# Causal attention and a ternary feed-forward net: keys and queries kept on chip unsplit, split per group by GpSimd, first group placed during the projections

## The chip, the cores and the metric

One NeuronCore of one Trainium2 chip. The metric is the device time of one execution in microseconds (us); a lower time is better. Engines are named TensorE (PE in the profile), VectorE (DVE), ScalarE (ACT), GpSimd (POOL) and SyncE (SP, which here only issues DMAs).

## The reference

The input x is [2, 2048, 256] in float32. `_ln` is a layer norm without weights.

```
h = _ln(x)
k, q, v = split(h @ W_kqv, 3)                  # 16 heads of 16
score = q.k / sqrt(256) + m[head] * (key_pos - query_pos)
attn = softmax(where(causal, score, -inf)) @ v
x = x + _ln(attn)
f = silu(lin(_ln(x), w1)) * lin(_ln(x), w2)     # 256 -> 1024, ternary weights with a scale per output
f = gelu(lin(f, h1)); f = gelu(lin(f, h2))      # 1024 -> 1024
x = x + _ln(lin(f, w3))                         # 1024 -> 256
```

## The kernel before

**Precision.** TensorE's fast float32 format (F32R) keeps fewer bits than float32. So a value is split into a high part (a copy rounded to F32R) and a low part (the value less the high part), and a product becomes three: high by high, high by low, low by high. ScalarE makes the high parts, VectorE the low ones.

**Stage 1, projections** (`stage_projections`, lines 104 to 385). Eight blocks of 512 tokens, in pairs of buffers u = 0, 1. For a block, VectorE finds mean and variance (`layernorm_stats`), GpSimd the inverse deviation (`inverse_deviation`), VectorE normalises (line 258), TensorE transposes (line 352), ScalarE and VectorE split the result into `xh` and `xl` (lines 321, 265). TensorE then forms four chunks of keys and queries (line 362, 24 matmuls of 512 columns), the transposes of the next block, and the values (line 374, 24 matmuls of 256 columns). ScalarE and VectorE split keys and queries into `kqh` and `kql` (lines 327, 269); ScalarE copies the values to `vt` (line 334). SyncE stores all of it in DRAM: eight DMAs to `kst` and `qst` and one to `vs` per block (lines 199, 203). It waits until a block's stores have landed (line 205) and only then lets the buffer be used again: `out_free` (line 206), for which ScalarE waits ahead of its first key copy (line 324) and VectorE ahead of its first subtraction (line 276). GpSimd's queue loads x (lines 223, 231). The loads of group 0 for stage 2 stand on SyncE's queue between the stores of the last blocks (lines 211, 214, 215). A barrier ends the stage.

**Stage 2, attention** (`stage_attention`, lines 501 to 743). The 16 heads of two batches are 8 groups of 4 heads. A group's tiles `ks` and `qs` (two tiles each, two heads a tile) hold per head 48 rows of split keys or queries (keys: high, high, low; queries: high, low, high), 8 rows of ramps against slopes, which give the distance term, and in `qs` two cut rows, which subtract the row maximum. They are double-buffered: `n % 2` picks `ks`, `qs`, `vg` or `att_ks`, `att_qs`, `att_vg`. A group has 40 steps (i, j): 512 queries of tile i against 128 keys j. `attention_schedule` (line 468) writes one order for all engines. In each step it has four maxima for 20 steps later (`LEAD`): TensorE multiplies into one of three `ring` banks (line 702, with line 705 for the mask), VectorE reduces the bank (line 639). It has four scores (lines 675, 678), two exponentials on ScalarE (line 612) and the values of the step before (line 690). The first 20 steps' maxima stand ahead of all scores (a lead-in), and a group's maxima begin at step 20 of the group before. Events `cut` (four a group, one per tile i) take the row maxima through TensorE and VectorE, and SyncE places them in `qs` by eight DMAs of 2 KB (line 581), having waited for those of the cut before (line 576). In group n the cuts of its own tiles 2 and 3 stand at steps 4 and 20, those of the next group's tiles 0 and 1 at steps 24 and 32. The scores of a tile wait for its cut (line 737): tile 2 at step 12, tile 3 at step 24. The event `load` for the next group stands at step 2 (line 489): SyncE waits until the group before has let go of the buffer (line 570), then issues 16 DMAs of keys, queries and slopes and one of values (lines 70 to 73 and 78). The first maxima of a group wait for all of it (line 723).

Beside this GpSimd checks whether the ternary weights are exact in F32R (`find_inexact`, line 780): 22 pieces of 128 x 1024, each loaded after the one before is done and passed through six operations (lines 795 to 810). The result picks the number of passes in stages 3 and 4.

**Stages 3 and 4** are the feed-forward net; the change does not touch their work.

The wait that sets the order in stage 1, and the order of a load in stage 2:

```python
205  sp.wait_ge(stored[u], 16 * STORES * (b * QB // 2 + ii + 1))
206  sp.sem_inc(out_free, 1)
...
324  act.wait_ge(out_free, g + 1)
...
489  if s == 2 and n + 1 < GROUPS:
490      out.append(("load", n + 1, None))
...
723  pe.wait_ge(loaded[n % 2], load_count(n))
```

Of the kernel before, what the change touches and what calls it, by code (L numbers as in the profile page):

```python
# [45 lines left out]
LOADS = 4 * GH + 1  # L46
STORES = 2 * 2 * DC + 1
# [6 lines left out]
CHECK_STEPS = 6  # L54
HUGE = 2.0 ** 100


def load_ramp(eng, env, u):

    for h in range(GH):  # L60
        row = HALF * (h % 2) + R_MIX
        eng.dma_start(env["ks"][u][h // 2][row:row + 2 * QB + 2, :].bitcast(F32), env["ramp_r"][:, :].bitcast(F32)).then_inc(env["ramp_set"][u], 16)


def load_heads(eng, env, n, u, heads):

    kst, qst, loaded = env["kst"], env["qst"], env["loaded"][u]
    for h in heads:
        k, q, base = env["ks"][u][h // 2], env["qs"][u][h // 2], HALF * (h % 2)
        eng.dma_start(k[base:base + HD, :].bitcast(F32), kst[n * GH + h, 0:HD, :]).then_inc(loaded, 16)  # L70
        eng.dma_start(k[base + HD:base + R_MIX, :].bitcast(F32), kst[n * GH + h, :, :]).then_inc(loaded, 16)
        eng.dma_start(q[base:base + HD, :].bitcast(F32), qst[n * GH + h, HD:2 * HD, :]).then_inc(loaded, 16)
        eng.dma_start(q[base + HD:base + R_CUT, :].bitcast(F32), qst[n * GH + h, :, :]).then_inc(loaded, 16)
# [30 lines left out]
def stage_projections(nc, env):  # L104

    consts, kst, qst, vs = env["consts"], env["kst"], env["qst"], env["vs"]
    x, w_kqv, m = env["x"], env["w_kqv"], env["m"]
    with ExitStack() as ctx:
# [10 lines left out]
        sel = consts[:, P:P + 8]  # L119
        w_raw = sb("w_raw", [P, DC, 3 * D])  # L120
# [16 lines left out]
        kqh = [sb(f"kqh{u}", [P, 2 * DC, TB], F32R) for u in range(2)]  # L137
        kql = [sb(f"kql{u}", [P, 2 * DC, TB], F32R) for u in range(2)]
        vt = [sb(f"vt{u}", [P, HG, NT, GH, VW]) for u in range(2)]
# [4 lines left out]
        ramp = sb("ramp", [2 * QB + 2, S])  # L144
        rank_raw = sb("rank_raw", [P, 2, P])
# [3 lines left out]
        ramp_done = sem("ramp_done")  # L149
        x_in = [sem(f"x_in{u}") for u in range(2)]  # L150
        w_hi_done = sem("w_hi_done")
# [10 lines left out]
        kqh_done = sem("kqh_done")  # L162
        kql_done = sem("kql_done")
# [3 lines left out]
        out_free = sem("out_free")  # L167
# [5 lines left out]
        @block.sync  # L173
        def _(sp):
            sp.dma_start(consts[:, :], env["consts_in"]).then_inc(w_in, 16)
            sp.dma_start(w_raw[:, :, :], w_kqv.rearrange("(c p) n -> p c n", p=P)).then_inc(w_in, 16)
            sp.dma_start(m_col[:, :], m.rearrange("h a b -> h (a b)").unsqueeze(1).broadcast_to([H, 8, 1])).then_inc(w_in, 16)
            sp.dma_start(ramp[:, :], env["ramp_in"]).then_inc(ramp_in, 16)
            sp.dma_start(rank_raw[:, :, :], env["rank_in"]).then_inc(rank_in, 16)
            sp.sem_inc(out_free, 2)  # L180
            sp.wait_ge(ramp_done, 1)
            load_ramp(sp, env, 0)
            sp.wait_ge(m_done, 5)
            for b in range(B):
                sp.dma_start(qst[b * H:(b + 1) * H, 2 * HD:, :],
                             m_wide[:, :, :].rearrange("p i q -> p (i q)").bitcast(F32)).then_inc(m_out, 16)

            def store_blocks(b, ii, last=False):

                for u in range(2):  # L190
                    g = QB * b + 2 * ii + u
                    sp.wait_ge(kql_done, 2 * DC * g + 4 * DC)
                    cols = bass.ds(ii * 2 * TB + u * TB, TB)
                    for c in range(DC):
                        heads = slice(b * H + c * (P // HD), b * H + (c + 1) * (P // HD))
                        for stack, src in ((kst, (kqh, kql)), (qst, (kql, kqh))):
                            chunk = c if stack is kst else DC + c
                            for k, part in enumerate(src):
                                sp.dma_start(stack[heads, k * HD:(k + 1) * HD, cols],
                                             part[u][:, chunk, :].bitcast(F32)).then_inc(stored[u], 16)  # L200
                    sp.wait_ge(v_done, 2 * g + 4)
                    dst = vs[b * HG:(b + 1) * HG, bass.ds(ii * 2 + u, 1)].rearrange("h q p t c -> p (q h) (t c)")
                    sp.dma_start(dst, vt[u][:, :, :, :, :].rearrange("p h t g c -> p h (t g c)")).then_inc(stored[u], 16)
                    if not last:
                        sp.wait_ge(stored[u], 16 * STORES * (b * QB // 2 + ii + 1))
                        sp.sem_inc(out_free, 1)

            with sp.Fori(0, QB // 2) as ii:
                store_blocks(0, ii)
            sp.wait_ge(m_out, 16 * B)  # L210
            load_heads(sp, env, 0, 0, range(GH // 2))
            with sp.Fori(0, QB // 2 - 1) as ii:
                store_blocks(1, ii)
            load_heads(sp, env, 0, 0, range(GH // 2, GH))
            load_values(sp, env, 0, 0)
            store_blocks(1, QB // 2 - 1, last=True)

        @block.gpsimd
        def _(pool):
            nc.gpsimd.memset(env["eps"][:, :], EPS)  # L220
            nc.gpsimd.memset(env["neg_half"][:, :], -0.5).then_inc(half_done, 1)
            for u in range(2):
                pool.dma_start(xs[u][:, :, :], x_blocks[u]).then_inc(x_in[u], 16)
            pool.wait_ge(half_done, 1)

            def one(g, u, load):
                pool.wait_ge(stats, STATS * g + STATS)
                inverse_deviation(nc, pool, mv[u], tmp[u], rs[u], env, rstd, 2 * g)
                if load:
# [3 lines left out]
            with pool.Fori(0, BLOCKS // 2 - 1) as r:  # L233
                for u in range(2):
                    one(2 * r + u, u, True)
            for u in range(2):
                one(BLOCKS - 2 + u, u, False)

        @block.vector
        def _(dve):  # L240
# [7 lines left out]
            dve.sem_inc(xl_done, DC)  # L248
            dve.sem_inc(kql_done, 2 * DC)
            def find_stats(g, u):  # L250

                dve.wait_ge(x_in[u], 8 * (g - u) + 16)
                layernorm_stats(nc, dve, lambda t: xs[u][:, t, :], st[u], mv[u], stats, STATS * g)

            def normalise(g, u):
                dve.wait_ge(rstd, 2 * g + 2)
                for t in range(NT):
# [4 lines left out]
            def x_lo(g, u):  # L262
                for c in range(DC):
                    dve.wait_ge(xh_done, DC * g + c + 1)
                    nc.vector.tensor_tensor(xl[u][:, c, :], ps_x[c][:, :], xh[u][:, c, :].bitcast(F32), ALU.subtract).then_inc(xl_done, 1)

            def kq_lo(g, u, c):
                dve.wait_ge(kqh_done, 2 * DC * g + c + 1)
                nc.vector.scalar_tensor_tensor(kql[u][:, c, :], ps_kq[c][:, :], 1.0 if c < DC else SCORE_SCALE,
                                               kqh[u][:, c, :].bitcast(F32), ALU.mult, ALU.subtract).then_inc(kql_done, 1)  # L270

            def body(g, u, more):

                if more:
                    find_stats(g + 1, 1 - u)
                dve.wait_ge(out_free, g + 1)
                kq_lo(g, u, 0)
                if more:
                    normalise(g + 1, 1 - u)
                for c in range(1, 2 * DC):  # L280
                    kq_lo(g, u, c)
                if more:
                    x_lo(g + 1, 1 - u)

            find_stats(0, 0)
# [3 lines left out]
            normalise(0, 0)  # L289
            x_lo(0, 0)  # L290
            dve.wait_ge(ramp_in, 16)
            nc.vector.tensor_copy(env["ramp_r"][:, :], ramp[:, :]).then_inc(ramp_done, 1)
# [12 lines left out]
            with dve.Fori(0, BLOCKS // 2 - 1) as r:  # L305
                for u in range(2):
                    body(2 * r + u, u, True)
            body(BLOCKS - 2, 0, True)
            body(BLOCKS - 1, 1, False)

        @block.scalar
        def _(act):
# [5 lines left out]
            def x_hi(g, u):  # L318
                for c in range(DC):
                    act.wait_ge(x_t, DC * g + c + 1)  # L320
                    nc.scalar.activation(xh[u][:, c, :], ps_x[c][:, :], ACT.Copy).then_inc(xh_done, 1)

            def body(g, u, more):
                act.wait_ge(out_free, g + 1)
                for c in range(2 * DC):
                    act.wait_ge(kq_ps, 2 * DC * g + c + 1)
                    nc.scalar.activation(kqh[u][:, c, :], ps_kq[c][:, :], ACT.Copy,
                                         scale=1.0 if c < DC else SCORE_SCALE).then_inc(kqh_done, 1)
                if more:
                    x_hi(g + 1, 1 - u)  # L330
                for v in range(2):
                    act.wait_ge(v_ps, 2 * g + v + 1)
                    for t in range(2):
                        last = nc.scalar.activation(vt[u][:, :, 2 * v + t, :, 0:HD],
# [3 lines left out]
            x_hi(0, 0)  # L338
            with act.Fori(0, BLOCKS // 2 - 1) as r:
# [6 lines left out]
        def _(pe):  # L346
# [8 lines left out]
            def body(g, u, more):  # L355
# [10 lines left out]
                if more:  # L366
                    turn(g + 1, 1 - u)
# [966 lines left out]
```

## Time and profile before

| | us |
|---|---|
| median of 3 runs | 1748.07 |
| lowest, highest of the runs | 1740.16, 1748.88 |
| time of the profiled execution | 1744.67 |
| its span in the trace | 1743.0 |
| stage 1 ends, first maxima of stage 2 | 176.9 |
| TensorE busy | 1597.3 (92%) |
| VectorE busy | 1104.5 (63%) |
| ScalarE busy | 884.6 (51%) |
| GpSimd busy | 372.1 (21%) |

The profile is of one execution. "Busy" is the time in which an engine works on instructions; matmuls are pipelined and overlap a little, so busy TensorE is not TensorE at its peak. The granted clock is the share of full speed that TensorE had. A wait names the engine that waited, the instruction it then began, and what released it. Line numbers are those of the kernel before.

### The profile page before, as it was taken

What the parts mean: (1) busy time and instruction counts of PE and PEld (TensorE: products, weight loads), DVE (VectorE), ACT (ScalarE), POOL (GpSimd) and SP (SyncE); (2) the same over time, 40 slices, a digit from 0 to 9 for tenths busy, and PEclk for the clock granted to TensorE, in tenths of its full rate; (3) what the DMA queues carried; (4) which work ended last, traced back from release to release, by engine and by line L of the source; (5) the groups of instructions that cost most, each with busy time, mean ns of one, the idle gap of its engine ahead of it and who ended that gap; (6) DMA issues with size and microseconds to landing.
All of it is one profiled execution on the core that took longest, in us unless ns stands there. A gap on an engine that the chain in (4) does not pass through costs nothing. (4 is left out here: it accounts for less than half of the span.)

```text
span 1743.0 us, 26807 instructions
## 1 busy us (share of the span) xinstructions
PE 1597.3 (92%) x9888; PEld 1063.1 (61%) x9888; DVE 1104.5 (63%) x2200; ACT 884.6 (51%) x1160; POOL 372.1 (21%) x234
## 2 busy tenths in 40 slices
PE   6553899999999999999999987999999979999997
PEld 5443654544445454454545435888888867888886
DVE  6331898989988898898989826444444325333443
ACT  3221057657675766667676775444444434333432
POOL 2000467567576753000000000000000000000000
PEclk9776589999999999999999999999999989999999
DMA  5556440511506042050500014111111324312111
GB/s 169 177 173 177 135 91 27 98 45 42 101 27 117 26 76 43 2 93 2 93 2 2 5 70 121 72 71 59 66 68 72 133 79 142 128 74 72 72 72 37
DMA packets 64291, 136.33 MB, mean 78 GB/s; under 512 B 5866, under 2 KB 42090, under 8 KB 57450
## 3 DMA queue, kind: packets, MB, share of 16 engines
q1 hardware_dynamic: 59876, 119.33, 24.6%
q0 software_dynamic: 4320, 15.73, 3.1%
q8 instruction: 60, 0.98, 0.2%
q14 instruction: 35, 0.29, 0.1%
HBM read 85.37 MB, written 48.50 MB: 77 GB/s over the span
## 5 line engine op out<-in xcount | busy, mean ns | idle before, releaser
L639 DVE TENSOR_REDUCE att_part_max<-att_ring 128x1 f32<-128x512 f32 (+3 forms) x1280 | 695.2, 602 | 81.1 <-PE att_ring L705 51.9
L612 ACT ACTIVATE att_probs<-att_ps_s 128x1024 f32<-128x1024 f32 (+3 forms) x640 | 544.3, 895 | 325.6 <-PE att_ps_s L678 185.6
L702 PE MATMUL att_ring<-ks,qs 56*128 56x512 f32 (+3 forms) x640 | 234.6, 483 | 28.7 <-DVE att_vg L624 26.9
L702 PE MATMUL att_ring<-att_ks,att_qs 56*128 56x512 f32 (+3 forms) x640 | 221.1, 448 | 0.3
L838 PE MATMUL fout_ps<-fout_ah,fout_h2h 128*128 128x512 f32 x512 | 201.4, 393 | 9.0 <-DVE fout_al L1186 8.8
L702 PEld LDWEIGHTS att_ring<-ks,qs 56*128 56x128 f32 x640 | 105.0, 199 | 165.1 <-DVE att_part_max L639 120.9
L838 PE MATMUL fin_ps<-fin_hh,fin_h1h 128*128 128x512 f32 x512 | 202.3, 395 | 3.0 <-DVE fin_hl L1016 3.0
L838 PE MATMUL fin_ps<-fin_hl,fin_h1h 128*128 128x512 f32 x512 | 201.0, 393 | 0.0
L838 PE MATMUL fout_ps<-fout_al,fout_h2h 128*128 128x512 f32 x512 | 200.8, 392 | 0.0
L702 PEld LDWEIGHTS att_ring<-att_ks,att_qs 56*128 56x128 f32 x640 | 94.0, 185 | 144.9 <-DVE att_part_max L639 129.6
L675 PE MATMUL att_ps_s<-att_qs,att_ks 58*128 58x512 f32 (+3 forms) x640 | 158.7, 407 | 9.0 <-DMA att_qs<-att_cut_lo 6.4
L675 PE MATMUL att_ps_s<-qs,ks 58*128 58x512 f32 (+3 forms) x640 | 160.2, 401 | 4.4 <-DMA qs<-att_cut_lo 4.2
L690 PE MATMUL att_ps_o<-att_probs,att_vg 128*32 128x512 f32 (+3 forms) x1280 | 152.3, 548 | 0.1
L690 PE MATMUL att_ps_o<-att_probs,vg 128*32 128x512 f32 (+3 forms) x1280 | 151.5, 546 | 0.0
L1193 DVE TENSOR_TENSOR fout_bl<-fout_hg,fout_bh 128x512 fp32r<-128x512 f32 x64 | 44.3, 692 | 147.9 <-ACT fout_bh L1164 147.9
L1022 DVE SCALAR_TENSOR_TENSOR fin_hf<-fin_ps,scales_sb,fin_gate 128x512 f32<-128x512 f32 x64 | 48.0, 750 | 138.6 <-ACT fin_gate L980 138.6
L1162 ACT ACTIVATE fout_hg<-fout_ps,scales_sb 128x512 f32<-128x512 f32 x64 | 44.1, 690 | 173.7 <-PE fout_ps L838 173.7
L990 ACT ACTIVATE fin_ho<-fin_ps,scales_sb 128x512 f32<-128x512 f32 x64 | 44.1, 689 | 155.9 <-PE fin_ps L838 130.4
L838 PEld LDWEIGHTS fout_ps<-fout_ah,fout_h2h 128*128 128x128 f32 x512 | 97.1, 190 | 31.1 <-DVE fout_al L1186 9.2
L838 PEld LDWEIGHTS fin_ps<-fin_hh,fin_h1h 128*128 128x128 f32 x512 | 97.2, 190 | 25.2 <-DVE fin_hl L1016 5.3
L838 PEld LDWEIGHTS fout_ps<-fout_al,fout_h2h 128*128 128x128 f32 x512 | 97.1, 190 | 19.9
L838 PEld LDWEIGHTS fin_ps<-fin_hl,fin_h1h 128*128 128x128 f32 x512 | 97.2, 190 | 19.8
(132 smaller groups left out, 2410.8 us busy)
## 6 DMA issues: line engine op xcount, KB each, us to landing
h<-fin_ho SPq DMA_DIRECT2D x16, 1024.0 KB, 3.8
att<-h SPq DMA_DIRECT2D x8, 2048.0 KB, 9.0
qs<-qst SPq DMA_DIRECT2D x16, 320.0 KB
att_qs<-qst SPq DMA_DIRECT2D x16, 320.0 KB
vs<-qkv_vt SPq DMA_DIRECT2D x8, 544.0 KB
kst<-qkv_kqh SPq DMA_DIRECT2D x16, 256.0 KB
kst<-qkv_kql SPq DMA_DIRECT2D x16, 256.0 KB
qst<-qkv_kql SPq DMA_DIRECT2D x16, 256.0 KB
```

The source lines that it names most:

```text
L612: nc.scalar.activation(probs[k % P_SLOTS][:, 2 * p:2 * p + 2, skip:TB], ps_s[p][:, :, skip:TB], ACT.Exp).then_inc(exp_done, 1)
L639: nc.vector.reduce_max(part_max[:, h, t, c:c + 1], bank[:, 0:max_width(t, c)], axis=AX.X).then_inc(ring_used, 1)
L675: last = nc.tensor.matmul(ps_s[p][:, e, skip:TB], ks[n % 2][p][rows, j * P:(j + 1) * P], qs[n % 2][p][rows, i * TB + skip:(i + 1) * TB], s ...
L690: last = nc.tensor.matmul(ps_o[OW * h:OW * (h + 1), skip:TB], vg[n % 2][:, col:col + OW], probs[k % P_SLOTS][:, h, skip:TB], start=(j == 0 ...
L702: last = nc.tensor.matmul(bank[:, 0:w], qs[n % 2][p][rows, t * P:(t + 1) * P], ks[n % 2][p][rows, c * TB:c * TB + w], start=True, stop=not ...
L838: last = nc.tensor.matmul(out, w[:, c, o * P:(o + 1) * P], xx[:, c, :], start=(n == 0), stop=(n == len(pairs) * chunks - 1))
L990: nc.scalar.activation(ho[:, o % HALFC, :], ps_2[o % 2][:, :], ACT.Gelu, scale=scales[:, 2, o:o + 1]).then_inc(gelu_done, 1)
L1022: nc.vector.scalar_tensor_tensor(hf[o % 2][:, :], ps_1[o % 2][:, 1, :], scales[:, 1, o:o + 1], gate[o % 2][:, :], ALU.mult, ALU.mult).then ...
L1162: nc.scalar.activation(hf[o % 2][:, :], ps_3[o % 4][:, :], ACT.Gelu, scale=scales[:, 3, o:o + 1]).then_inc(gelu_done, 1)
L1193: nc.vector.tensor_tensor(bl[:, o, :], hf[o % 2][:, :], bh[:, o, :].bitcast(F32), ALU.subtract).then_inc(bl_done, 1)
```

## The change

Keys and queries go from PSUM to tiles in SBUF in full float32 (`kq_early`, the unused second half of `att`, `kq_late`), by ScalarE alone. Nothing of them goes to DRAM. Group 0 is split in two halves of the sequence by ScalarE and VectorE inside stage 1, and SyncE places it there. Groups 1 to 7 are split by GpSimd in stage 2, between pieces of the weight check, and SyncE copies the parts from SBUF into `ks` and `qs`. The values still pass through DRAM; their stores are on GpSimd's queue, and x of block 0 is loaded by SyncE. The slopes go to DRAM once. The load stands at step 7 instead of 2; there are three probability buffers instead of four. The weight check has four operations a piece and fetches a piece ahead. The loops of stage 1 are written out.

```diff
-LOADS = 4 * GH + 1
-STORES = 2 * 2 * DC + 1
+LOADS = 7 * GH + 1
+LOADS_FIRST = 6 * GH
-CHECK_STEPS = 6
+CHECK_STEPS = 4
+def load_slopes(eng, env, n, u):
+    for h in range(GH):
+        q, row = env["qs"][u][h // 2], HALF * (h % 2) + R_MIX
+        eng.dma_start(q[row:row + 2 * QB, :].bitcast(F32), env["slopes"][n % HG * GH + h]).then_inc(env["loaded"][u], 16)
+def place_high(eng, env, n, u, r, hi, cols=slice(0, S)):
+    places = ((0, HD), (0, 2 * HD))[r]
+    for h in range(GH):
+        tile, base = (env["ks"], env["qs"])[r][u][h // 2], HALF * (h % 2)
+        for at in places:
+            eng.dma_start(tile[base + at:base + at + HD, cols].bitcast(F32), hi[head_rows(n, h), cols].bitcast(F32)).then_inc(env["loaded"][u], 16)
+def place_low(eng, env, n, u, r, cols=slice(0, S)):
+    b, c, _ = group_rows(n)
+    at = (2 * HD, HD)[r]
+    for h in range(GH):
+        tile, base = (env["ks"], env["qs"])[r][u][h // 2], HALF * (h % 2)
+        eng.dma_start(tile[base + at:base + at + HD, cols].bitcast(F32), env["kq"][b][c][r][head_rows(n, h), cols]).then_inc(env["loaded"][u], 16)
...
 stage 1, SyncE
+            for half in range(2):
+                cols = slice(half * S // 2, (half + 1) * S // 2)
+                for r in range(2):
+                    sp.wait_ge(first_hi_done, 2 * half + r + 1)
+                    place_high(sp, env, 0, 0, r, first_hi[r], cols)
+                    sp.wait_ge(first_lo_done, 2 * half + r + 1)
+                    place_low(sp, env, 0, 0, r, cols)
+            for u in range(2):
+                sp.wait_ge(stored[u], 16 * (QB // 2))
             load_values(sp, env, 0, 0)
...
 stage 1, GpSimd
+            def store_values(g):
+                b, i = divmod(g, QB)
+                pool.wait_ge(v_done, 2 * g + 4)
+                dst = vs[b * HG:(b + 1) * HG, i:i + 1].rearrange("h q p t c -> p (q h) (t c)")
+                pool.dma_start(dst, vt[g % 2][:, :, :, :, :].rearrange("p h t g c -> p h (t g c)")).then_inc(stored[g % 2], 16)
+            for g in range(BLOCKS):
+                u = g % 2
                 pool.wait_ge(stats, STATS * g + STATS)
                 inverse_deviation(nc, pool, mv[u], tmp[u], rs[u], env, rstd, 2 * g)
+                if g + 2 < BLOCKS:
                     pool.wait_ge(xn_done, g + 1)
                     pool.dma_start(xs[u][:, :, :], x_blocks[g + 2]).then_inc(x_in[u], 16)
+                if g >= 2:
+                    store_values(g - 2)
+            for g in range(BLOCKS - 2, BLOCKS):
+                store_values(g)
...
 stage 1, ScalarE
+            def keys_and_queries(g):
+                b, i = divmod(g, QB)
+                for n in range(2 * DC):
+                    act.wait_ge(kq_ps, 2 * DC * g + n + 1)
+                    r, c = divmod(n, DC)
+                    nc.scalar.activation(kq[b][c][r][:, i * TB:(i + 1) * TB], ps_kq[n][:, :], ACT.Copy,
+                                         scale=1.0 if r == 0 else SCORE_SCALE).then_inc(kq_done, 1)
+            def split_first(half):
+                _, _, rows = group_rows(0)
+                cols = slice(half * S // 2, (half + 1) * S // 2)
+                act.wait_ge(kq_done, DC * QB * (half + 1))
+                for r in range(2):
+                    nc.scalar.activation(first_hi[r][rows, cols], kq[0][0][r][rows, cols], ACT.Copy).then_inc(first_hi_done, 1)
+            x_hi(0)
+            for g in range(BLOCKS):
+                keys_and_queries(g)
+                if g + 1 < BLOCKS:
+                    x_hi(g + 1)
+                values(g)
+                if g == QB // 2 - 1 or g == QB - 1:
+                    split_first(g // (QB // 2))
...
-P_SLOTS = 4
+P_SLOTS = 3
+LOAD_STEP = 7
-        if s == 2 and n + 1 < GROUPS:
+        if s == LOAD_STEP and n + 1 < GROUPS:
...
 stage 2, SyncE, event load
-                    load_heads(sp, env, n, n % 2, range(GH))
+                    load_slopes(sp, env, n, n % 2)
                     load_values(sp, env, n, n % 2)
+                    for r in range(2):
+                        sp.wait_ge(split_done, 4 * (n - 1) + 2 * r + 1)
+                        place_high(sp, env, n, n % 2, r, split_hi(n, r))
+                        sp.wait_ge(split_done, 4 * (n - 1) + 2 * r + 2)
+                        place_low(sp, env, n, n % 2, r)
...
 stage 2, GpSimd
+            def split(n, pieces_done=0):
+                if n > 1:
+                    pool.wait_ge(checked, CHECK_STEPS * pieces_done + 1)
+                b, c, rows = group_rows(n)
+                if n > 1:
+                    pool.wait_ge(loaded[(n - 1) % 2], placed(n - 1))
+                for r in range(2):
+                    part, hi = env["kq"][b][c][r][rows, :], split_hi(n, r)[rows, :]
+                    if n == 1 and r == 1:
+                        pool.wait_ge(loaded[1], 16 * (4 * GH + 1))
+                    nc.gpsimd.tensor_copy(hi, part).then_inc(split_done, 1)
+                    pool.wait_ge(split_done, 4 * (n - 1) + 2 * r + 1)
+                    nc.gpsimd.tensor_tensor(part.bitcast(F32R), part, hi.bitcast(F32), ALU.subtract).then_inc(split_done, 1)
+                    pool.wait_ge(split_done, 4 * (n - 1) + 2 * r + 2)
+            split(1)
+            pool.wait_ge(loaded[1], 16 * LOADS)
+            nc.gpsimd.memset(exact, 0.0).then_inc(checked, 1)
+            for first, last, n in ((0, 4, 2), (4, 9, 3), (9, 14, 4), (14, 19, 5), (19, 22, 6), (22, 22, 7)):
+                find_inexact(nc, pool, env, pieces, first, last, raw_in, rest, exact, checked)
+                split(n, last)
...
 weight check, per piece
+        nc.gpsimd.tensor_copy(rest.bitcast(F32R), raw[n % 2]).then_inc(done, 1)
+        nc.gpsimd.tensor_tensor(rest, raw[n % 2], rest, ALU.subtract).then_inc(done, 1)
+        nc.gpsimd.tensor_scalar(rest, rest, 0.0, None, ALU.is_equal).then_inc(done, 1)
+        nc.gpsimd.tensor_tensor(exact, exact, rest, ALU.add).then_inc(done, 1)
```

## Rows read from the trace of the kernel before

**Rows 1.** The page, busy us, share of the span and instructions of each engine.
```profile
PE 1597.3 (92%) x9888; PEld 1063.1 (61%) x9888; DVE 1104.5 (63%) x2200; ACT 884.6 (51%) x1160; POOL 372.1 (21%) x234
```

**Rows 2.** Windows of stage 1: length, busy us (count) by engine, granted clock, DMA share, GB/s.
```profile
29.90:39.20 9.30, 9.30 (x58) 8.16 (x58) 6.84 (x19) 4.69 (x10) 2.02 (x3) 1.00 0.81 234
39.20:150.90 111.70, 67.53 (x331) 59.05 (x330) 36.09 (x93) 26.74 (x60) 8.49 (x13) 0.77 0.56 173
150.90:176.60 25.70, 0.00 (x0) 0.00 (x0) 0.11 (x2) 0.00 (x0) 0.00 (x0) 0.57 0.74 191
```

**Rows 3.** Waits, 0 to 178 us: waiter <- releaser: total us, times, longest.
```profile
ACT qkv_kqh L327 <- SPq L206: 59.5, 6, 16.0
...
PE att_ring L702 <- DVE att_vg L624: 26.9, 1, 26.9
```

**Rows 4.** Windows of one group of attention each, columns as in rows 2.
```profile
430.60:532.00 101.40, 100.64 (x791) 51.37 (x791) 91.29 (x181) 69.71 (x85) 71.95 (x34) 1.00 0.29 62
...
636.50:741.50 105.00, 102.07 (x792) 52.24 (x792) 91.33 (x181) 69.80 (x85) 16.54 (x8) 0.97 0.25 45
```

**Rows 5.** Who waited for line 581, attention (us, times); timeline, one such wait.
```profile
  PE att_ps_s L675: 10.6, 6
...
356.54 1.22 PE L675 MATMUL att_ps_s<-att_qs,att_ks 58*128 58x512 f32 x3 [2.44 <-DMA att_qs<-att_cut_lo]
```

**Rows 6.** Timeline of stage 1: start, duration; V copies of two blocks, first transposes.
```profile
26.32 1.09 PE L352 MATMUL qkv_ps_x<-consts,raw 128*128 128x128 f32 x8 [0.78 <-DVE raw L258]
...
30.28 0.66 ACT L334 ACTIVATE qkv_vt<-qkv_ps_v 128x256 f32<-128x256 f32 x2 [0.75 <-PE qkv_ps_v L374]
...
39.58 0.66 ACT L334 ACTIVATE qkv_vt<-qkv_ps_v 128x256 f32<-128x256 f32 x2 [0.75 <-PE qkv_ps_v L374]
```

**Rows 7.** DMA issues of the whole run: queue, count, KB each, median us to landing.
```profile
raw<-in_h POOLq DMA_DIRECT2D x8, 512.0 KB, 4.0
...
xs<-x SPq DMA_DIRECT2D x8, 512.0 KB, 4.3
...
xs<-in_x POOLq DMA_DIRECT2D x4, 512.0 KB, 7.2
```

**Rows 8.** Timeline of SyncE's queue, the ramp copies out of SBUF.
```profile
186.85 3.18 SPq L62 DMA_DIRECT2D att_ks<-ramp_r  x4
```

**Rows 9.** Timeline of SyncE's issues and of the first maxima of a group.
```profile
240.76 0.57 SPq L581 DMA_DIRECT2D qs<-att_cut_lo  x1
...
274.26 0.33 PE L702 MATMUL att_ring<-att_ks,att_qs 56*128 56x128 f32 x2
...
431.02 0.32 SPq L70 DMA_DIRECT2D att_ks<-kst  x1
...
442.20 0.58 SPq L581 DMA_DIRECT2D qs<-att_cut_hi  x1
...
446.52 0.57 SPq L581 DMA_DIRECT2D qs<-att_cut_lo  x1
...
480.83 0.33 PE L702 MATMUL att_ring<-att_ks,att_qs 56*128 56x128 f32 x2
```

**Rows 10.** Windows, columns as in rows 2: a load in attention, ramp copies in stage 1.
```profile
326.00:355.00 29.00, 28.02 (x228) 14.97 (x227) 27.82 (x55) 18.14 (x25) 10.97 (x6) 1.00 0.86 157
20.50:21.00 0.50, 0.50 (x2) 0.33 (x1) 0.50 (x1) 0.00 (x0) 0.00 (x0) 1.00 1.02 131
```

**Rows 11.** Groups of instructions, GpSimd: busy us, mean ns of one, idle before.
```profile
L804 POOL TENSOR_SCALAR att_diff<-att_diff 128x1024 f32<-128x1024 f32 x22 | 61.0, 2774 | 4.2 <-POOL att_diff L801 4.2
L798 POOL TENSOR_TENSOR att_diff<-raw,att_hi_part 128x1024 f32<-128x1024 f32 x22 | 52.1, 2370 | 4.1 <-POOL att_hi_part L795 4.1
...
L795 POOL CAST att_hi_part<-raw 128x1024 fp32r<-128x1024 f32 x22 | 22.7, 1032 | 124.4 <-DMA raw<-in_h2w 42.8 <-DMA raw<-in_h 41.4 <-DMA raw<-in_w 40.1
```

**Rows 12.** Windows of line 639 alone: VectorE busy us (count), clock, DMA share, GB/s.
```profile
330.00:434.00 104.00, 86.14 (x160) 0.97 0.30 63
...
746.00:850.00 104.00, 90.03 (x166) 1.00 0.25 45
```

More of the change, by code:

```diff
@@ L119, in stage_projections @@
         sel = consts[:, P:P + 8]
+        vt = [sb(f"vt{u}", [P, HG, NT, GH, VW]) for u in range(2)]
+        first_hi = [sb(f"first_hi{r}", [P, S], F32R) for r in range(2)]
         w_raw = sb("w_raw", [P, DC, 3 * D])
@@ L182, in _ @@
+            sp.wait_ge(ramp_in, 16)
             load_ramp(sp, env, 0)
[L183 to L214, printed above, removed]
+            sp.wait_ge(m_out, 16)
+            load_slopes(sp, env, 0, 0)
+            for half in range(2):
[5 more added lines that the diff above has]
+                    place_low(sp, env, 0, 0, r, cols)
@@ L260, in normalise, with x_lo @@
                 last.then_inc(xn_done, 1)
-            def x_lo(g, u):
+            def x_lo(g):
                 for c in range(DC):
                     dve.wait_ge(xh_done, DC * g + c + 1)
[L265 to L285, printed above, removed]
+                    nc.vector.tensor_tensor(xl[g % 2][:, c, :], ps_x[c][:, :], xh[g % 2][:, c, :].bitcast(F32), ALU.subtract).then_inc(xl_done, 1)
+            def split_first(half):
+                _, _, rows = group_rows(0)
+                cols = slice(half * S // 2, (half + 1) * S // 2)
+                for r in range(2):
+                    part = kq[0][0][r][rows, cols]
+                    dve.wait_ge(first_hi_done, 2 * half + r + 1)
+                    nc.vector.tensor_tensor(part.bitcast(F32R), part, first_hi[r][rows, cols].bitcast(F32), ALU.subtract).then_inc(first_lo_done, 1)
+            find_stats(0)
             dve.wait_ge(w_in, 48)
@@ L304, in _ @@
             nc.vector.tensor_copy(m_wide[:, :, :], m_b[:, :].unsqueeze(2).broadcast_to([P, QB, TB])).then_inc(m_done, 1)
[L305 to L309, printed above, removed]
+            for g in range(1, BLOCKS):
+                x_lo(g)
+                if g + 1 < BLOCKS:
+                    find_stats(g + 1)
+                    normalise(g + 1)
+                if g == QB // 2 or g == QB:
+                    split_first(g // (QB // 2) - 1)
         @block.scalar
@@ L365, in body, with values @@
                     last.then_inc(kq_ps, 1)
-                if more:
-                    turn(g + 1, 1 - u)
+            def values(g):
                 for v in range(2):
@@ L514, in stage_attention @@
         ident, rank_q, rank_k = env["consts"][:, 0:P], env["rank"][:, 0, :], env["rank"][:, 1, :]
+        probs = [sb(f"probs{n}", [P, GH, TB]) for n in range(P_SLOTS)]
+        o_t = sb("o_t", [P, TB])
         part_max = sb("part_max", [P, GH, ST, QB])
@@ L525, in stage_attention @@
         ks, qs, vg = env["ks"], env["qs"], env["vg"]
-        o_t = sb("o_t", [P, TB])
-        probs = [sb(f"probs{n}", [P, GH, TB]) for n in range(P_SLOTS)]
         ps_s = [bank(f"ps_s{p}", (P, 2, TB)) for p in range(2)]
@@ new lines, in check_pieces, with find_inexact, fetch @@
+        out += [flat[:, o:o + W_PIECE] for o in range(0, flat.shape[1], W_PIECE)]
+    return out
+def find_inexact(nc, pool, env, pieces, first, last, raw_in, rest, exact, done):
+    raw = [r[:, :, :].rearrange("p t d -> p (t d)") for r in env["raw"]]
+    def fetch(n):
+        pool.dma_start(raw[n % 2], pieces[n]).then_inc(raw_in[n % 2], 16)
+    if first < last:
+        pool.wait_ge(done, CHECK_STEPS * first + 1)
+        fetch(first)
+    for n in range(first, last):
+        pool.wait_ge(done, CHECK_STEPS * n + 1)
+        if n + 1 < last:
+            fetch(n + 1)
+        pool.wait_ge(raw_in[n % 2], 16 * (n // 2) + 16)
+        nc.gpsimd.tensor_copy(rest.bitcast(F32R), raw[n % 2]).then_inc(done, 1)
+        pool.wait_ge(done, CHECK_STEPS * n + 2)
+        nc.gpsimd.tensor_tensor(rest, raw[n % 2], rest, ALU.subtract).then_inc(done, 1)
+        pool.wait_ge(done, CHECK_STEPS * n + 3)
+        nc.gpsimd.tensor_scalar(rest, rest, 0.0, None, ALU.is_equal).then_inc(done, 1)
+        pool.wait_ge(done, CHECK_STEPS * n + 4)
+        nc.gpsimd.tensor_tensor(exact, exact, rest, ALU.add).then_inc(done, 1)
```

216 lines of the change are left out of this document (94 added, 122 removed).

## Prediction

> **What bounds the kernel now.** Three stages follow one another, and I read each by itself. The page's busy line comes first [rows 1]: TensorE 92%, VectorE 63%; no engine stands for the whole. The windows by stage [rows 2] give the projections away: from 29.9 to 39.2 us TensorE is busy all 9.30 us at full clock and does one block; from 39.2 to 150.9 it is busy for 67.53 of 111.7 us at a mean clock of 0.77, with DMA at 0.56; from 150.9 to 176.6 nothing computes and DMA is at 0.74. The waits of that stretch [rows 3] name the reason: ScalarE waits 59.5 us for SyncE's count of landed stores (line 206), TensorE 26.9 us for the stage to end. The projections are bound by storing split keys and queries to DRAM.
>
> In attention TensorE and VectorE are both nearly full. Windows of one group each [rows 4] show 101.4 us at clock 1.00 against 105.0 us at 0.97; the seven windows cut in this way took 102.0, 105.1, 101.4, 104.5, 105.0, 101.5 and 103.0 us. TensorE waited six times, 10.6 us in all, for cut rows to land [rows 5]. The dense stage has no part in the change.
>
> **Part 1: no key/query stores.** Each block loses eight 256 KB stores on SyncE, four VectorE subtractions and the wait for all of them. What stays is TensorE's work, with a period of 9.30 us in the one block that waited for nothing (V copies at 30.28 and 39.58 [rows 6]). The other engines fit into this: ScalarE's ten operations are 4.69 us of the 9.30 [rows 2], VectorE loses four and normalises a block ahead. Twice a split for group 0 comes on top (two ScalarE copies, two VectorE subtractions of 64 x 1024: some 2 us an engine, an estimate from the 4.69 us of ten copies of 256 and 512 columns); it hides in the 4.6 us that ScalarE has free. Block 0's V copies end at 30.28 + 0.66 = 30.94. Seven blocks at 9.30 are 65.1; the last has no transposes for a successor (-1.0). The ramp copy, which goes, had held back the first transposes by 0.78 us [rows 6]: -0.8. **V copies end at 94.2 us.**
>
> Then comes what nothing hides: the last V store, now issued by GpSimd (0.8 us), its landing, and the V load of group 0, which SyncE issues when all stores have landed and the first maxima wait for. For the landing the nearest rows are 512 KB on GpSimd's queue: 4.0 us (weights, quiet) and 7.2 us (x, among stores) [rows 7]. I take 5.5, nearer to the quiet one, since the key/query stores are gone. The load is 0.4 + 4.3 us as for xs on SyncE's queue [rows 7]; semaphores 0.3. Attention starts at 94.2 + 0.8 + 5.5 + 4.7 + 0.3 = 105.5 us instead of 176.9 (177 is where rows 2 and the wait of rows 3 end): **-71.4 us**. Bounds: -76 (landing 4.0, VectorE less often idle in the lead-in) to -60 (two blocks some us late).
>
> SyncE's placing of group 0 (4 ramps, 4 slopes, 48 half-row copies) can start its second half near 61 us; 24 issues at 0.8 us (four ramp copies took 3.18 [rows 8]) end near 81, before 94.2. Cost nothing; with that cover gone, up to 20 us.
>
> **Part 2: the load moves from step 2 to step 7.** The load of the next group starts at 431.02 and the running group's third cut goes only behind it, at 442.20 [rows 9]. DMA is busy for 29 us [rows 10], the cut lands late, TensorE waits (2.44 us in one group [rows 5]), and its clock then falls to half: 3% of 105 us at half speed are some 6 us [rows 4]. Now the cut goes first. The four windows above 102 us give back 3.7 + 3.1 + 3.6 + 1.6 = **-12.0 us**. Bounds: -12 and 0, if another transfer is late in its place.
>
> **Part 3: placing from on-chip copies.** A load is 29 issues in place of 17, with the same bytes (3.96 MB), 3.15 MB of them as 24 copies of 16 rows x 8 KB out of SBUF. It starts when the cut is out, at 447.1, and the next group's first maxima come at 480.83 [rows 9]: 33.7 us. The old load took 29 with a 0.5 MB weight fetch in it. The nearest rows for SBUF to SBUF are ramp copies of 10 rows: 131 GB/s while they move [rows 10], and 0.8 us each, 102 GB/s, by the issue [rows 8]. At 131 the 24 copies take 24.0 us, slopes and V (0.82 MB) at the old load's 157 GB/s 5.2, landing 2: 31 us, in time by 2.5. At 102 with a weight fetch (3.3 us) inside: 30.9 + 5.2 + 3.3 + 2 = 41.4, late by 7.7. I take 31 and **0 us** for groups 2 to 7, since the ramps moved faster than they were issued. Queued behind the placing on SyncE is only the fourth cut, due from step 20 and needed at step 24, 10 us later.
>
> By the Trainium skill, "SBUF — State Buffer", section "Door 1: The DMA port swizzle", sixteen neighbouring partitions reach 4 of 16 DMA ports of 27.2 GB/s each. An estimate from that page is 1.2 us a copy, 36 us a load, 2.4 us late, so that the sum would be some 25 us higher.
>
> **Part 4: GpSimd.** It splits seven groups, each by two casts and two subtractions of 64 x 2048, twice the columns of [rows 11]: 2 x (2.06 + 4.74) plus gaps = 14.5 us. A check piece falls from six operations to four: 1.03 + 2.37 + 2.77 + 2.37 with gaps = 9.3 us, its fetch now ahead. Five pieces and a split are 61 us in a group's 101. Group 1 is the tightest, since its queries share a buffer with its keys: slopes, V and twelve key copies 17.2, landing 2, cast 2.3, eight high copies 8.0 (the subtraction runs beside them), four low ones 4.0, landing 2, together 35.5 us, against 32.9 from the cut (241.3) to group 1's first maxima (274.26) [rows 9]. Late by 2.6 at the slow copies and early at fast ones: **+2 us**, bounds 0 and +10. VectorE's maxima take 0.538 us with GpSimd at work and 0.542 without [rows 12]: no contention to pay. V stores sit on GpSimd's queue behind its inverse deviation and x load. One goes out some 6 us into the next block, and ScalarE writes its buffer again 8 us into the block after that: 11 us to land, more than rows 7 show.
>
> **Part 5: small.** Three probability buffers for four cost nothing by order: the exponential of step k needs the values of k-3, which TensorE does before the scores of k. The reduction at the end gets one wait and one small operation more: +0.3.
>
> **Sum** against the profiled execution's 1744.67 us (span 1743.0; 3.4 us under the runs' median of 1748.07): -71.4 - 12.0 + 2 + 0.3 = 1663.6, **taken as 1664 us**.
>
> **Rivals.**
> A. The placing is late in every group. For: 16 source rows on few partitions, the issue of such a copy took 0.8 us, only 2.5 us to spare. Against: 131 GB/s in rows 10. A wait costs 1.2 us more than itself (rows 4 differ by 3.6, the wait of rows 5 was 2.44). Late by 2.4 in seven groups is +25, 1689 us, about where the page's port figure puts this same mechanism; late by 7.7 is +62, 1726 us. Middle 1695. Chance 0.22.
> B. The projections don't keep 9.30 us: a V store or an x load on GpSimd's queue is late beside the placing, and the clock falls in the hole. A block at half clock costs 9.3 us more; three of them +28, 1692 us. For: 7.2 us landings under load. Against: 11 us of room. Chance 0.10.
> C. The later load doesn't do what it should: another cut is late instead. 1676 us. Chance 0.08.
> D. Slower than before: the copies of A at under 85 GB/s. The kernel has 81 us to lose; that is 11.6 a group, a load of 44 us, 1.54 us a copy. At 2.2 us a copy the load takes 60, seven groups lose 27.5 each, and the time is 1856. No row shows so slow a copy of rows. Chance 0.04.
> The forecast has 0.54, with a range of its own of 1652 to 1674; 0.02 is for mixtures near no change. The range is 1650 to 1705: the quick ends of parts 1 and 3 below, B, C and most of A above. About 0.5% is what a measurement of this kernel can tell from no change; faster 0.94, same 0.02, slower 0.04.
>
> **What would show it.** Right: one block per 9.3 us up to about 95 us with clock 1.00; first maxima near 105; no scores waiting for cut rows; groups of 101.4 us at clock 1.00. Wrong: TensorE waiting for DMA on ks or qs at a group's first maxima (A, D), ScalarE waiting for V stores or VectorE for x (B), waits for cut rows with the group at 105 us (C), SyncE waiting for GpSimd's splits past group 1.

## The result and the profile after

The changed kernel takes 1667.67 us (median of 4 runs, 1661.32 to 1669.04) against 1746.67 us before (4 runs): a ratio of 0.9546, 95% interval 0.951 to 0.9583. Forecast were 1664 us, range 1650 to 1705. The profiled execution is the quickest of the four (1661.32 us, span 1659.5), so its trace is 83.5 us shorter than that of before. Of these, 77.7 are gone when the first maxima start and 5.6 between the first and the last scores; the dense stage keeps its length.

The page, busy line (as rows 1), and windows of stage 1 and of three groups (columns as in rows 2):

```profile
PE 1586.6 (96%) x9888; PEld 1053.6 (63%) x9888; DVE 1088.4 (66%) x2172; ACT 888.9 (54%) x1164; POOL 344.7 (21%) x225
```
```profile
29.00:38.30 9.30, 9.30 (x59) 8.15 (x58) 4.34 (x15) 4.70 (x10) 2.78 (x4) 1.00 0.71 193
38.30:47.60 9.30, 9.30 (x59) 8.16 (x58) 6.62 (x17) 6.35 (x12) 2.79 (x4) 1.00 0.55 132
...
75.50:84.80 9.30, 9.30 (x58) 8.16 (x57) 3.35 (x11) 4.70 (x10) 1.98 (x3) 1.00 0.59 152
...
94.20:99.20 5.00, 0.03 (x2) 0.03 (x2) 0.32 (x4) 0.00 (x0) 1.23 (x2) 0.70 0.30 111
...
158.50:266.00 107.50, 104.77 (x790) 53.64 (x788) 91.51 (x181) 69.73 (x85) 64.45 (x33) 0.95 0.35 68
...
468.40:569.00 100.60, 100.51 (x789) 51.52 (x788) 91.14 (x181) 69.69 (x85) 41.84 (x20) 1.00 0.34 57
```

Against [rows 2], six windows of 9.30 us in a row are now full, the ones with group 0's split too (the second line: 6.35 us of ScalarE in place of 4.70). The group windows of [rows 4] have come down to 100.6 to 101.3 us, but one, of 107.5 us, is longer than any before.

The timeline around the end of stage 1:

```profile
78.14 0.51 SPq L102 DMA_DIRECT2D vg<-vs  x1
...
93.45 0.66 ACT L347 ACTIVATE qkv_vt<-qkv_ps_v 128x256 f32<-128x256 f32 x2 [0.70 <-PE qkv_ps_v L399]
...
94.41 0.75 POOL L233 DMA_DIRECT2D vs<-qkv_vt  x1 [7.68 <-ACT qkv_vt L347]
98.72 1.89 POOL L638 CAST xo_xn<-kq_early 64x2048 fp32r<-64x2048 f32 x1 [3.57 <-POOLq L132]
...
99.17 0.48 PE L767 MATMUL att_ring<-ks,qs 56*128 56x128 f32 x2 [5.75 <-DVE att_vg L687]
```

V copies end at 94.11 (forecast 94.2), as in [rows 6] one block each 9.30 us. But V of group 0 is loaded at 78.14 already, 16 us ahead of the last V store.

The timeline of group 1's load, which belongs to the long window:

```profile
163.39 1.48 SPq L79 DMA_DIRECT2D att_qs<-slopes  x4
164.91 0.39 SPq L102 DMA_DIRECT2D att_vg<-vs  x1
165.35 6.35 SPq L88 DMA_DIRECT2D att_ks<-xo_xn  x8
171.74 2.64 SPq L97 DMA_DIRECT2D att_ks<-kq_early  x4
...
183.33 1.89 POOL L638 CAST xo_xn<-kq_early 64x2048 fp32r<-64x2048 f32 x1 [78.11 <-DMA att_ks<-kq_early]
...
185.25 6.42 SPq L88 DMA_DIRECT2D att_qs<-xo_xn  x8
...
199.05 0.48 PE L767 MATMUL att_ring<-att_ks,att_qs 56*128 56x128 f32 x2 [2.65 <-DMA att_qs<-kq_early]
```

GpSimd waits 78 us for the keys to land before it may cast the queries into the same buffer, SyncE has nothing to place from 174.4 to 185.25, and TensorE waits 2.65 us. Its clock is at half afterwards (windows around it; the last column but two is the clock):

```profile
196.00:198.00 2.00, 0.40 (x4) 0.00 (x0) 0.86 (x3) 0.41 (x1) 0.00 (x0) 1.00 0.55 86
198.00:200.00 2.00, 0.95 (x6) 0.96 (x8) 0.26 (x2) 0.00 (x0) 0.95 (x1) 0.66 0.00 0
200.00:202.00 2.00, 2.00 (x12) 1.41 (x9) 0.67 (x4) 1.53 (x2) 1.11 (x2) 0.50 0.27 49
...
208.00:210.00 2.00, 2.00 (x20) 1.70 (x16) 0.97 (x3) 0.64 (x2) 1.90 (x2) 0.78 0.00 1
```

A later load, of which nothing is shared and in which no fetch falls, is issued from 473.26 on. Its copies move at the rate of [rows 10] until the transfers end near 502.6, after 29.3 us:

```profile
498.00:500.00 2.00, 2.00 (x17) 1.21 (x17) 1.78 (x4) 1.23 (x3) 0.00 (x0) 1.00 1.04 127
...
502.00:504.00 2.00, 2.00 (x14) 0.83 (x15) 1.77 (x4) 1.53 (x2) 0.00 (x0) 1.00 0.29 41
```

### The profile page after: what moved, and what is told of

Its sections match the earlier page's. It is cut to its first block and busy times, and to the rows that moved or that the text cites. A ratio compares the mean times of both kernels' runs of the same rounds, so it can differ in the third digit from the quotient of the medians.

```text
span 1659.5 us, 26261 instructions
## 1 busy us (share of the span) xinstructions
PE 1586.6 (96%) x9888; PEld 1053.6 (63%) x9888; DVE 1088.4 (66%) x2172; ACT 888.9 (54%) x1164; POOL 344.7 (21%) x225
```

## The experiments

Ratios are to the kernel before, run on the same chip each time. They are quoted with 95% intervals; the kernel before had medians of 1746.14 to 1747.82 us in them.

**The load's step alone, in the kernel before.**

```diff
-        if s == 2 and n + 1 < GROUPS:
+        if s == 7 and n + 1 < GROUPS:
```

> The kernel before with the load at step 7 instead of 2, nothing else. Theory (part 2 of the prediction holds alone): the third cut goes ahead of the load, no scores wait for cut rows, group windows of 101 us at clock 1.00 in place of 105.0 at 0.97; 12 us shorter, ratio 0.993. Rival (the gain in the changed kernel came from taking keys and queries off DRAM): the waits stay, or the old load of 29 us is late for the next group's maxima; ratio 1.000 or above.

1733.97 us, ratio 0.9922 (0.9894 to 0.9951): 12.2 us by the medians, 13.6 by the ratio, and 9 to 18 by its interval. The 10.6 us of waits for cut rows [rows 5] are down to 1.0 us, and the windows of a group are 101.5 and 100.5 us (waits of TensorE in attention; one window):

```profile
PE att_ps_s L675 <- DMA att_qs<-att_cut_lo: 1.0, 1, 1.0
```
```profile
429.50:530.00 100.50, 100.42 (x790) 51.38 (x787) 91.10 (x181) 69.60 (x85) 65.15 (x31) 1.00 0.32 65
```

Part 2 is shown by itself: the waits go and the windows shrink, with nothing else changed.

**The same step undone in the changed kernel.**

```diff
-LOAD_STEP = 7
+LOAD_STEP = 2
```

> The changed kernel with its load put back from step 7 to step 2, nothing else. Theory (the order of cut and load is worth as much or more here, since a load of copies out of SBUF lands 31 us after its first issue, and the cut behind it is needed 26 to 28 us after): scores wait for cut rows 3 to 5 us in each of groups 1 to 6 and the clock falls after each, group windows 106 to 108 us; group 1, now loaded during the lead-in, loses its wait (-6.5). Total 25 to 35 us longer than the changed kernel, ratio to the kernel before 0.970. Rival (the copies land well before the cut is needed, the order has become idle): no waits, only group 1's gain, ratio 0.951.

1692.61 us, ratio 0.9702 (0.9672 to 0.9733), 25 us over the changed kernel. Seven waits for cut rows come to 23.0 us. Group 1's window has none, where 3 to 5 us had been expected; the next two windows have 105.7 and 106.8 us, where 106 to 108 had been expected. One of the waits and two windows:

```profile
381.00 1.22 PE L740 MATMUL att_ps_s<-qs,ks 58*128 58x512 f32 x3 [3.38 <-DMA qs<-att_cut_lo]
```
```profile
248.10:349.40 101.30, 100.68 (x789) 51.31 (x789) 91.38 (x181) 69.82 (x85) 85.55 (x43) 1.00 0.33 77
...
455.10:561.90 106.80, 101.53 (x789) 52.25 (x789) 91.45 (x181) 69.91 (x85) 40.41 (x19) 0.97 0.32 54
```

So the order of cut and load is worth about twice as much in the changed kernel as in the one before. That the 24 copies out of SBUF are the reason fits, since the load is what is in the cut's way, but is not tested by itself.

**V of group 0 loaded after all stores**, as the prediction had read the change.

```diff
             for u in range(2):
-                sp.wait_ge(stored[u], 16 * (QB // 2))
+                sp.wait_ge(stored[u], 16 * (BLOCKS // 2))
             load_values(sp, env, 0, 0)
```

> The changed kernel with the V load of group 0 issued only when all eight V stores have landed, as the prediction had read it. Theory (the start of attention came 6 us earlier than predicted because the V load was already on chip): V load is issued near 99.5, first maxima at 104 to 106 us instead of 99.2, total 5 to 6 us longer, ratio to the kernel before 0.958. Rival (something else sets the start, the end of the stage on GpSimd's queue): first maxima stay at 99 to 100 us, no change of the total.

1673.3 us, ratio 0.9581 (0.9561 to 0.96). The interval overlaps that of the changed kernel, so the timeline decides:

```profile
95.69 0.75 POOL L233 DMA_DIRECT2D vs<-qkv_vt  x1 [7.68 <-ACT qkv_vt L347]
99.16 0.40 SPq L102 DMA_DIRECT2D vg<-vs  x1
...
103.89 0.48 PE L767 MATMUL att_ring<-ks,qs 56*128 56x128 f32 x2 [9.19 <-DMA vg<-vs]
```

From the store's issue to the first maxima it is 8.2 us, in the changed kernel 4.8. (The V copies themselves ended 1.3 us later in this execution, at 95.40.) Group 2's maxima waited 4.8 us for placed rows here, so the total holds more than the edit. The store had landed 3.5 us after its issue began, where I had said 5.5 + 0.8. The load took 4.7 as forecast.

**The last V store on SyncE's queue.** SyncE waits for the copies of block 7 and issues the store with a semaphore of its own; GpSimd issues the other seven. (Not shown: `g` and `dst` as in `store_values`, and the wait for this semaphore in `values_stored`.)

```diff
+            g = BLOCKS - 1
...
+            sp.wait_ge(v_done, 2 * g + 4)
...
+            sp.dma_start(dst, vt[g % 2][:, :, :, :, :].rearrange("p h t g c -> p h (t g c)")).then_inc(env["stored_last"], 16)
...
-            for g in range(BLOCKS - 2, BLOCKS):
-                store_values(g)
+            store_values(BLOCKS - 2)
```

> The changed kernel with the last block's V store issued by SyncE instead of GpSimd. From GpSimd's last issue (94.4, 0.75 us) to the barrier it is 3.6 us in the changed kernel, where the kernel before had 0.5 us from SyncE's last issue. Theory (a queue of GpSimd with a DMA in flight holds the stage's end until its descriptors are done or it has landed): first maxima at 96 to 96.5 us instead of 99.2, 3 us shorter, ratio 0.953. Rival (the barrier takes this long for another engine): first maxima stay at 99 us, no change.

1665.07 us, ratio 0.952 (0.9488 to 0.9551); the interval overlaps that of the changed kernel, so the total decides nothing. The timeline does:

```profile
94.90 0.39 SPq L224 DMA_DIRECT2D vs<-qkv_vt  x1
95.71 1.89 POOL L643 CAST xo_xn<-kq_early 64x2048 fp32r<-64x2048 f32 x1 [8.22 <-POOLq L132]
...
96.16 0.33 PE L772 MATMUL att_ring<-ks,qs 56*128 56x128 f32 x2 [1.98 <-DVE att_vg L692]
```

The stage ends 0.8 us after SyncE's issue instead of 4.3 us after GpSimd's, and the first maxima start 1.3 us after the issue begins instead of 4.8. Whether GpSimd's queue holds the stage until the store has landed or until its descriptors are written isn't told apart. In this execution, which took 1673.41 us, group 2's maxima waited 6.1 us for placed rows, and those of groups 3, 4 and 7 for 0.5 to 0.8 us. From group 2's load to group 3's it was 116.2 us. The wait for group 2 (waits of TensorE):

```profile
PE att_ring L772 <- DMA qs<-att: 6.1, 1, 6.1
```

**A buffer of its own for group 1's queries.** The two weight-check buffers are free until then; the edit (not shown here) also allocates them as one tile, `raw_pair`, so that they lie side by side.

```diff
+            if r == 0:
+                return env["kq_stage"]
-            return env["kq_early"][:, S:].bitcast(F32R) if r == 1 and n > 1 else env["kq_stage"]
+            return env["kq_early"][:, S:].bitcast(F32R) if n > 1 else env["raw_stage"]
...
-                    if n == 1 and r == 1:
-                        pool.wait_ge(loaded[1], 16 * (4 * GH + 1))
```

> The changed kernel with a buffer of its own for group 1's high queries (the two weight-check buffers, free until then), so that GpSimd splits keys and queries at once. Theory: the 107.5 us of group 0's window, against 101 of the later groups, come from the queries' split waiting for the keys' landing (GpSimd idle 78 us until 183.3) and from the clock that falls in the hole: window 101 us at clock 1.00, no wait of group 1's maxima, 6.5 us shorter, ratio to the kernel before 0.951. Rival (the copies themselves take the time, with 12 more issues in one run on SyncE): SyncE's load then ends near 195 as now, the maxima still wait 2 to 3 us, less than 2 us gained.

1659.83 us, ratio 0.9511 (0.9495 to 0.9527). GpSimd now splits the queries at once, and the window is as the others (timeline; window):

```profile
106.45 1.89 POOL L638 CAST raw_pair<-kq_early 64x2048 fp32r<-64x2048 f32 x1
```
```profile
159.90:260.60 100.70, 100.62 (x790) 51.52 (x789) 91.29 (x181) 69.81 (x86) 56.38 (x30) 1.00 0.37 73
```

The shared buffer cost 6.8 us (107.5 less 100.7) for a wait of 2.65. The total fell as expected, but its interval overlaps that of the changed kernel, so here too the window decides.

**Two probability buffers**, on top of the own buffer; the third stays allocated.

```diff
-P_SLOTS = 3
+P_SLOTS = 2
```

> The kernel with group 1's own buffer, and two probability buffers used instead of three (the third stays allocated). Theory (the values that a buffer waits for come before the scores of its step in TensorE's order, so the number of buffers costs nothing down to two): ratio to the kernel before 0.951 as with three, ScalarE's waits for scores unchanged at some 290 us. Rival (ScalarE does run ahead of the values, and buffers are slack that TensorE's order doesn't show): ScalarE waits for the values in every step, group windows 103 us or more, ratio 0.96.

1663.73 us, ratio 0.9526 (0.9499 to 0.9552), which includes 0.951. ScalarE never waits for values. It waits 8 us more for scores than with three buffers. With this goes one wait of TensorE, for placed rows of group 2, which has nothing to do with the probability buffers:

```profile
PE att_ring L768 <- DMA qs<-att: 4.1, 1, 4.1
```

**Slopes and V ahead of the cut**, on top of the own buffer. At the new event `ready` SyncE issues slopes and values, at `load` the 24 copies only.

```diff
+        if s == 2 and n + 1 < GROUPS:
+            out.append(("ready", n + 1, None))
         if s == LOAD_STEP and n + 1 < GROUPS:
             out.append(("load", n + 1, None))
```

> The kernel with group 1's own buffer, and slopes and V of a load issued at step 2, ahead of the cut; only the 24 copies stay at step 7. In two of the profiles so far the first maxima of group 2 waited 4.8 and 6.1 us for placed rows, where the weight check's fetches fell into the load; in two others not. Theory (the load has only 2 us to spare, and 5 us of it are slopes and V): the copies land 26 us after the cut, no maxima wait for placed rows in any group, seven windows of 100.6 to 101.5 us, ratio to the kernel before 0.949. Rival (slopes and V delay the cut by what they give the copies): scores wait for cut rows at 1 us or more a group; ratio 0.953 or above.

1658.9 us, ratio 0.9491 (0.9465 to 0.9517). No maxima wait for placed rows, as expected; scores wait 1.2 us in all for cut rows. Not as expected, one group took 103.9 us between its load events: its scores waited 0.36 us for a cut at 510.08, and the clock fell (window):

```profile
510.00:515.00 5.00, 4.92 (x25) 2.71 (x25) 2.96 (x10) 2.98 (x4) 4.89 (x2) 0.53 0.00 1
```

The interval doesn't separate this kernel from the own buffer alone.

**All three.**

> Group 1's own buffer, slopes and V at step 2, and the last V store on SyncE's queue, together. The theories add: 6.5 us for the buffer, 3 for the end of the stage, and 3 on average for the fetches in the load; first maxima at 96.2, group windows near 101, total near 1655, ratio to the kernel before 0.947. Rival (the gains hide each other, or the earlier start only moves a wait): no better than the own buffer alone, 0.951.

1654.09 us (6 runs), ratio 0.947 (0.9445 to 0.9496), the best complete kernel here, 13 us under the changed one, with no overlap of the intervals. One window is again long, after a wait of 0.54 us (timeline of TensorE and of GpSimd's queue; windows):

```profile
500.56 0.62 POOL L864 DMA_DIRECT2D raw_pair<-in_h2w  x1 [0.30 <-POOL kq_late L648]
501.19 0.54 POOL L864 DMA_DIRECT2D raw_pair<-in_w  x1
...
505.78 0.60 PE L748 MATMUL att_ps_s<-att_qs,att_ks 58*128 58x512 f32 x2 [0.54 <-DMA att_qs<-att_cut_lo]
```
```profile
356.20:456.80 100.60, 100.52 (x790) 51.47 (x788) 91.19 (x181) 69.72 (x85) 63.64 (x31) 1.00 0.36 67
456.80:560.90 104.10, 103.49 (x790) 52.42 (x789) 91.61 (x182) 70.01 (x86) 40.42 (x19) 0.97 0.30 55
```
```profile
505.00:510.00 5.00, 4.46 (x26) 2.53 (x26) 3.35 (x10) 2.54 (x3) 4.82 (x3) 0.62 0.03 11
510.00:515.00 5.00, 5.00 (x30) 1.52 (x28) 3.02 (x6) 3.31 (x4) 4.61 (x4) 0.70 0.03 6
```

**Without the weight check's fetches**, in the kernel of all three and in the changed kernel. Only two pieces are loaded, and the check runs on them again for the other twenty, so those weights are not checked.

```diff
     def fetch(n):
-        pool.dma_start(raw[n % 2], pieces[n]).then_inc(raw_in[n % 2], 16)
+        if n < 2:
+            pool.dma_start(raw[n % 2], pieces[n]).then_inc(raw_in[n % 2], 16)
...
-        pool.wait_ge(raw_in[n % 2], 16 * (n // 2) + 16)
+        pool.wait_ge(raw_in[n % 2], 16)
```

> The kernel of all three edits, with the same twenty fetches left out. In its profile one group window is 104.1 us against 100.6 of the others, after a wait of only 0.54 us for a cut that two fetches at once (1 MB at up to 437 GB/s) had held up, and a clock at half for some 6 us. Theory: without fetches that window is 100.6 at clock 1.00, total 3.5 us shorter, ratio 0.945. Rival (the wait belongs to the cut itself, or the clock falls for another reason): the window stays at 104, ratio 0.947.

1650.8 us, ratio 0.9445 (0.942 to 0.947). The intervals overlap, but the window is what was expected, and the wait is gone:

```profile
457.60:558.30 100.70, 100.61 (x790) 51.56 (x789) 91.31 (x182) 69.83 (x86) 38.65 (x16) 1.00 0.26 41
```

The edit takes away the fetches and the wait together. But in the kernel of all three another pair of fetches, at 403 us and up to 424 GB/s, fell where TensorE waited for nothing, and the clock stayed at 1.00; so the traffic alone doesn't lower it.

> The changed kernel, where the weight check fetches only its first two pieces and runs its four operations on these for the other twenty (left out: twenty loads of 512 KB, and with them the check of those weights). Theory (the median lies 6 us above the profiled execution because in most executions a fetch falls into group 2's load and its maxima wait): group 2's maxima never wait, total 1660 to 1662 in most runs, ratio to the kernel before 0.951. Rival (the spread of the runs is another matter, and the fetches cost nothing): median near 1667, ratio 0.955.

1661.57 us, ratio 0.9506 (0.948 to 0.9531) against 0.9546 (0.951 to 0.9583). The median is where it was expected, but the intervals overlap (0.951 to 0.9531), and group 2's maxima still waited 1.1 us, where none had been expected (timeline; windows):

```profile
304.49 0.33 PE L767 MATMUL att_ring<-ks,qs 56*128 56x128 f32 x2 [1.08 <-DMA qs<-att]
```
```profile
302.00:304.00 2.00, 1.41 (x9) 0.26 (x9) 1.88 (x4) 1.43 (x2) 0.00 (x0) 1.00 0.08 12
304.00:306.00 2.00, 1.51 (x15) 1.22 (x15) 0.78 (x3) 0.63 (x1) 1.53 (x1) 1.00 0.00 0
```

That the fetches make group 2's load late, as the theory has it, is not shown. Without them its transfers took about 32 us (119 GB/s from 296 to 300 us). With two fetches inside they took 31 and 32 us in the profiles of the changed kernel and of the own buffer, where no maxima waited for group 2, and 35 to 37 us in the three where they waited 4.1 to 6.1 us. What makes it slow in some executions stays open.

## Why the prediction was right

**Projections.** The period was read from the one block of [rows 2] that waited for nothing, and it held for all blocks: V copies ended at 94.11 against 94.2 forecast. The cover named for the placing held, too: SyncE's last copy went out at 78.0, ahead of the 81 that 0.8 us an issue had given.

**The start of attention** was 6.3 us early (99.17 against 105.5). The step that failed is the one that put the V store's landing and the V load on the path, because "SyncE issues [it] when all stores have landed". The change waits for batch 0's stores only, and group 0 needs no more; the V load was done long before. What then sets the start is another wait, which the prediction didn't have: 3.57 us in which GpSimd's queue holds the end of the stage after its last issue. On SyncE's queue it is gone. With the wait moved to all stores the first maxima came at 103.9, 8.5 us after the end of the V copies, against 5.1 in the changed kernel and 11.3 forecast. So 3.4 us of the error are the path. The other 2.8 are the landing: I had taken 5.5 us from [rows 7], and this store landed 2.7 us after its issue.

**Part 2** was sized at -12.0 and measured at -12.2 by the medians and -13.6 by the ratio in the kernel before. In the changed kernel it is worth more, 25 us; why is not shown.

**Part 3** was right by its own numbers in a quiet load: 131 GB/s from the ramps against 127 to 131, and 31 us with the landing against 29.3 to the end of the transfers and 2 of landing (group 1's transfers end at 197.0, its maxima start at 199.05). The next group's first maxima came 32.9 us after that load's start, so under 2 us were to spare. Group 2's load, with two fetches in it, took 31 us without the landing and had none to spare. So rival A is there in part: not in every group, but in group 2 in some executions (6.1, 4.8, 4.1 us in three of the profiles, 1.1 in one without fetches, none in the profile of the result). The forecast of 0 us has nothing for these waits.

An estimate from the Trainium skill ("SBUF — State Buffer", "Door 1: The DMA port swizzle") gave 36 us a load, at four ports of 27.2 GB/s, or 109, for copies one after another. The copies moved at 127 to 131 GB/s, so as an estimate of the load the measurement decides against it. It doesn't test the page's figure for one copy: the last issue of the quiet load ended at 494.3 and its transfers at 502.6, so copies of several heads, whose rows lie on other partitions, were in flight at once.

**Part 4**, the group 1 term: 35.5 us forecast from the load's start to the landing of the last query copy, 35.6 measured (163.39 to 199.0), late by 2.65 against 2.6. But the term was mis-sized, +2 for 6.8: I had priced the wait and given part of it back for copies that might be quick, and not the clock that follows it. Rival A's price, a wait and 1.2 us more, would have been too low as well. GpSimd's own operations were quicker than twice the rows (1.89 and 4.55 us against 2.06 and 4.74), and SyncE never waited for its splits past group 1.

**Part 5** holds for the buffers, down to two. Its 0.3 us for the reduction was not measured by itself.

**The sum.** -71.4 should have been -77.7, -12.0 held, +2 should have been +6.8. With these it gives 1662.1, against 1661.32 measured. The errors of 6.3 and 4.8 nearly cancel, which is luck: the profiled execution came out 2.3 us below the forecast and the median 3.7 above. Between the medians the change is -79.0 us, where the sum had -81.1. The account fits the profiled execution, the quickest of the four. What made the other three 5 to 8 us longer is in no trace; waits of group 2's maxima like those above would do it, but that is not shown.

## What to carry to other kernels

When a stage is bound by stores or waits, its new length can be read from the one stretch of it that waited for nothing. Before a landing is put on the path, read the count in the wait: here it was half of the stores, and the landing of the other half was not on the path of the V load. In a stage where TensorE is nearly full, a queue should carry what is needed first ahead of what is large, and a wait of TensorE has to be priced together with the clock that can fall behind it.

## What the runs showed of the hardware

- Issued by GpSimd, the last store of stage 1 held its end for 3.6 us after the issue, with all engines waiting; with the store on SyncE's queue it was 0.4.
- Copies of 16 rows of 8 KB from SBUF to SBUF moved at 127 to 131 GB/s, DMA share about 1, and took SyncE 0.65 to 0.9 us each to issue, against 0.32 for the same rows out of DRAM.
- The clock's share of a wait can be larger than the wait. A wait of 0.54 us lengthened a group by 3.5 us, one of 2.65 by 6.8, one of 2.44 (in the kernel before) by 4.5 against 100.6; each was followed by 7 to 10 us at half clock. After the wait of 6.1 us (last store on SyncE's queue) the clock was at half for 27 us.
- The length of the wait alone doesn't say whether the clock falls. A wait of 0.36 us for a cut cost 3.3 us with the clock (slopes and V ahead). Waits for placed rows, at a group's first maxima, of 0.53 us in the changed kernel, 0.64 and 0.80 (last store on SyncE's queue) and 1.08 (without fetches) left the clock at 1.00; the window with 1.08 took 101.9 us, the one with 0.53 101.3 (timeline of TensorE; window). What else decides stays open.

```profile
405.54 0.33 PE L767 MATMUL att_ring<-att_ks,att_qs 56*128 56x128 f32 x2 [0.53 <-DMA att_qs<-att]
```
```profile
367.10:468.40 101.30, 100.69 (x792) 51.59 (x791) 91.42 (x181) 69.87 (x86) 67.34 (x34) 1.00 0.39 67
```
